# A streamed three-layer MLP: the first transfer brings W1 and x of tile 0 together

**Profile.** How to read it: one execution, slowest core, us unless ns; L and a number is a source line. 1 busy time by engine, 2 the same in 40 slices (tenths; PEclk the granted TensorE clock), 3 DMA queues, 4 the chain that set the end, 5 groups by cost and what they waited for, 6 DMA issues and landing times.

```text
span 100.6 us, 1570 instructions
## 1 busy us (share of the span) xinstructions
PE 95.9 (95%) x416; PEld 70.8 (70%) x416; DVE 72.5 (72%) x199; ACT 76.7 (76%) x101; POOL 0.2 (0%) x4
## 2 busy tenths in 40 slices
PE   5979999999999999999999999999999999999971
PEld 2327877777787777777777777777777777777830
DVE  1138778877777877887777787778877777778831
ACT  5138888888878887998878887889878887889720
POOL 0000000000000000000000000000000000000000
PEclk9999999999999999999999999999999999999997
DMA  3899999999999999999999999999999999995000
GB/s 88 323 421 425 440 414 429 429 429 410 432 421 429 418 425 418 436 421 410 432 421 429 418 418 425 436 421 410 432 425 425 418 418 425 432 412 207 0 0 7
DMA packets 4905, 37.81 MB, mean 376 GB/s; under 512 B 676, under 2 KB 808, under 8 KB 808
## 3 DMA queue, kind: packets, MB, share of 16 engines
q1 hardware_dynamic: 4904, 37.79, 90.4%
HBM read 37.79 MB, written 0.00 MB: 376 GB/s over the span
## 4 chain that ended last, share of the span: by engine, by line
PE 90%; DMA 5%; DVE 1%; ACT 1%; issue 0%; SPq 0%; ACTq 0%
PE h_ps L178 88%; DMA raw<-xw 5%; PE h_ps L191 1%; ACT h L301 1%; DVE x_r L234 0%; SPq L129 0%; PE y_ps L198 0%; DVE h L267 0%; DVE y L271 0%; ACTq L300 0%
## 5 line engine op out<-in xcount | busy, mean ns | idle before, releaser
L178 PE MATMUL h_ps<-x_r,w_lo 128*128 128x512 f32 x192 | 76.1, 396 | 0.7 <-DVE x_r L234 0.7
L178 PE MATMUL h_ps<-x_r,w_hi 128*128 128x512 f32 x192 | 75.3, 392 | 0.0
L234 DVE CAST x_r<-raw 128x512 fp32r<-128x512 f32 x96 | 37.8, 422 | 16.1 <-DMA raw<-xw 16.1
L178 PEld LDWEIGHTS h_ps<-x_r,w_lo 128*128 128x128 f32 x192 | 36.0, 187 | 16.4 <-DVE x_r L234 4.4
L295 ACT ACTIVATE low_copy<-raw 128x1536 bf16<-128x1536 uint16 x32 | 46.9, 1467 | 0.0
L237 DVE TENSOR_TENSOR w_lo<-raw,w_hi 128x256 fp32r<-128x256 f32 x96 | 37.7, 420 | 4.9 <-ACT w_hi L293 2.8
L293 ACT ACTIVATE w_hi<-raw 128x768 fp32r<-128x768 f32 x32 | 27.2, 849 | 17.7 <-DMA raw<-xw 17.7
L178 PEld LDWEIGHTS h_ps<-x_r,w_hi 128*128 128x128 f32 x192 | 36.1, 188 | 5.5
L295 ACT ACTIVATION_READ_ACCUMULATOR low_copy<-raw (+1 forms) x32 | 6.0, 187 | 0.0
L170 PE MATMUL h_ps<-zeros 128*128 128x512 bf16 x10 | 4.5, 634 | 0.0
L170 PEld LDWEIGHTS h_ps<-zeros 128*128 128x128 bf16 x10 | 1.5, 152 | 2.7 <-issue 2.7
(11 more groups left out here) (13 smaller groups left out, 2.0 us busy)
## 6 DMA issues: line engine op xcount, KB each, us to landing
raw<-xw SPq DMA_DIRECT2D x31, 1152.0 KB, 8.6
raw<-xw SPq DMA_DIRECT2D x1, 1024.0 KB, 8.4
raw_w<-xw SPq DMA_DIRECT2D x1, 128.0 KB, 2.2
held<-consts SPq DMA_DIRECT2D x1, 36.0 KB, 8.2
out<-y SPq DMA_DIRECT2D x1, 2.0 KB
```

Of the source, the lines that this page charges most:

```text
L178: last = nc.tensor.matmul(h1_ps[:, m, :], of_tile(w, s, t, m), x_r[:, s, t * NB:(t + 1) * NB], start=False, stop=False, skip_group_check=True)
L234: return nc.vector.tensor_copy(x_r[:, s, t * NB:(t + 1) * NB], raw_x(s, t, 1))
```

**Old kernel.**

- median of 3 runs: 102.24 us (102.16 to 102.39)
- profiled execution: 102.39 us, its span 100.6 us
- TensorE matmul busy: 95.9 us (95%), 416 instructions
- VectorE, ScalarE busy: 72.5 us (72%), 76.7 us (76%)
- read from HBM: 37.79 MB, mean 376 GB/s over the span
- chain that ended last: PE 90%, DMA 5%, others about 1% each or less
- first transfer, 128 KB: 2.2 us from issue to landing
- 31 transfers of 1152 KB: median 8.6 us from issue to landing

**Task.**

```python
# r_x (512, 12288), W1 (256, 12288), W2 (32, 256), Wout (1, 32), all float32
h1 = relu(dot(r_x, W1.T) + b1)
h2 = relu(dot(h1, W2.T) + b2)
out = dot(h2, Wout.T) + bout        # (512, 1)
```

**Change tried.** The array's block 0 now also holds, at its start, W1 of tile 0 (256 values a partition) and x of tile 0 (512 values). The buffer `raw_w0` and the ring become two parts of one buffer, `landing`, so that these 768 values land next to each other with one transfer of 128 rows of 3072 bytes. The second transfer brings the rest of block 1, rows of 7168 bytes instead of 9216. ScalarE waits for the first transfer before it rounds W1 of tile 0, and VectorE waits for it once more before the loop; inside the loop each group still waits for its `landed` semaphore first.

```diff
-        raw = sb("raw", [P, RING, T * (NB + H1)])
-        raw_w0 = sb("raw_w0", [P, H1])
+        landing = sb("landing", [P, H1 + RING * XW])
+        raw_w0 = landing[:, 0:H1]
+        raw = landing[:, H1:].rearrange("p (s c) -> p s c", s=RING)
...
-            sp.dma_start(raw_w0[:], xw[0][:, XC + (T - 1) * H1:]).then_inc(w0_landed, 16)
-            for s in range(RING):
+            sp.dma_start(landing[:, 0:H1 + NB], xw[0][:, 0:H1 + NB]).then_inc(tile0_landed, 16)
+            sp.dma_start(raw[:, 0, NB:], xw[1][:, NB:]).then_inc(landed[0], 16)
+            for s in range(1, RING):
                 load(0, s)
...
                                     in_slot(w_hi, RING - 1, T - 1).bitcast(F32), ALU.subtract)
+            dve.wait_ge(tile0_landed, 16)
             with dve.Fori(0, rounds) as r:
...
-            act.wait_ge(w0_landed, 16)
+            act.wait_ge(tile0_landed, 16)
...
     xw[:-1, :, XW - H1:] = wg[:, :, :H1]
+    xw[0, :, :H1] = wg[0, :, :H1]
+    xw[0, :, H1:H1 + NB] = xg[0, :, :NB]
```

More of the change, by code:

```diff
@@ L30, in bass_three_layer_mlp @@
     XC = T * NB
+    XW = T * (NB + H1)
     with ExitStack() as ctx:
@@ L72, in bass_three_layer_mlp @@
         landed = [sem(f"landed{s}") for s in range(RING)]
-        w0_landed = sem("w0_landed")
+        tile0_landed = sem("tile0_landed")
         consts_landed = sem("consts_landed")
@@ L151, in _ @@
                     sp.sem_inc(g_free, -1)
-                    sp.dma_start(raw_w0[:], xw[g][:, XC + (T - 1) * H1:]).then_inc(g_landed, 16)
+                    sp.dma_start(raw_w0, xw[g][:, XC + (T - 1) * H1:]).then_inc(g_landed, 16)
                     sp.dma_start(raw[:, 0, :], xw[g + 1]).then_inc(g_landed, 16)
@@ L252, in _ @@
             dve.wait_ge(w_hi_ready, 1)
-            nc.vector.tensor_tensor(in_slot(w_lo, RING - 1, T - 1), raw_w0[:],
+            nc.vector.tensor_tensor(in_slot(w_lo, RING - 1, T - 1), raw_w0,
                                     in_slot(w_hi, RING - 1, T - 1).bitcast(F32), ALU.subtract)
+            dve.wait_ge(tile0_landed, 16)
             with dve.Fori(0, rounds) as r:
@@ L302, in upper_halves @@
                                          bias=b1_sb[:, m:m + 1]).then_inc(h1_ready[m], 1)
-            act.wait_ge(w0_landed, 16)
-            nc.scalar.activation(in_slot(w_hi, RING - 1, T - 1), raw_w0[:], ACT.Copy).then_inc(w_hi_ready, 1)
+            act.wait_ge(tile0_landed, 16)
+            nc.scalar.activation(in_slot(w_hi, RING - 1, T - 1), raw_w0, ACT.Copy).then_inc(w_hi_ready, 1)
             for s in range(RING):
```

**Effect.** New time over old: 0.9975, so close to no change.

The changed kernel took 102.07 us (median of 21 runs, 101.94 to 102.22), the kernel before 102.27 us beside it (21 runs, 102.16 to 102.63). The ratio is 0.9975, 95% interval 0.9965 to 0.9985: a gain of 0.25%, or 102.27 x 0.0025 = 0.26 us (0.15 to 0.36); the two medians differ by 0.20 us.

What follows compares the result with a forecast made beforehand. The prediction took the stream of transfers to bound the kernel, the end being the last landing plus a fixed tail. Its sum was 102.24 - 0.35 = 101.89 us, predicted as 101.9 us, range 101.5 to 102.35.

Steps and rivals of the forecast that it cites:

- The transfers set the end: Whole kernel: the stream of transfers bounds it, 2.78 us a group; the end is the last landing plus a fixed tail.
- The term of the sum: Start of the stream, 2.5 to 4.0 us: of 0.62 us lost, a little over half, 0.35 us, is gained.
- the slower end that the prediction held possible: Stream start: second transfer's start-up comes again in full, added 256 KB run at 258 GB/s, 0.40 us more: 102.64 us; slower 0.10.
- The reason given for the pause: Between the first two transfers: the first is used up at once and the second issued after it; 264 KB short, 0.62 us.
- More rides with it, more is gained: First transfer: the 256 KB that now ride with it would fill most of the pause; 0.35 us counted on.
- The off-path parts: W1 of tile 0 lands later but has time until the first matmul at 7.16 us; casts, splits and matmuls unchanged.
- the dip: Stream between 2.5 and 4.0 us: 372 KB moved where the steady rate would give 636 KB, 0.62 us lost.

**Why the prediction was right, and where its size was off.**

**The transfers set the end: right.** The prediction took the time to be the last landing plus a fixed tail. With the change the first group lands 0.30 us earlier and the last 0.31 us earlier, and the gain in time is 0.26 us (0.15 to 0.36). Where two matmuls on zeros let the first product start 0.69 us later after the landing, the kernel still took 102.06 us, 0.36% below the kernel before, no less than the change's gain; had TensorE set the end, it would have lost some 0.4 us. In the profile of the changed kernel the ten warm-up matmuls on zeros took 493 ns each on average instead of 634; in that other run they took 634 again, with the same gain, so their speed has no part in it either.

**The main cause: the DMA engines lose less time at the start of the stream, and the last of them is done sooner.** Every transfer ends on each of the 16 engines with a write of 4 bytes, and the group has landed when all 16 are through. For the first group (block 1) the writes that end its last transfer start at these times (us from the span's start):

```
first transfer(s)                       mean of 16   latest   lag   execution
128 KB (the kernel before)                 5.86       6.33   0.47    102.39
384 KB (the change)                        5.59       6.01   0.42    102.07
384 KB, two matmuls on zeros added         5.62       5.97   0.35    102.01
384 KB in rows of 1024 bytes               5.74       6.12   0.38    102.33
128 KB, then 256 KB                        6.00       6.40   0.40    102.44
128 KB from a second queue                 5.80       6.37   0.56    102.43
256 KB                                     5.56       5.77   0.21    101.90
896 KB                                     5.82       6.01   0.19    102.12
```

The last column is the time of the profiled execution. With the change the engines are through 0.27 us earlier on average and the latest 0.32 us earlier, and the execution is 0.32 us shorter. In all eight kernels the execution's time less that of the latest write is 96.04 to 96.21 us, while the means go with it less well: with 896 KB the engines are on average hardly earlier than before, but more even. The lag of the latest engine is not caught up: before the change it is 0.47 us at the first group and 0.44 to 0.46 us at the next 30, with 896 KB 0.19 and 0.16 to 0.18.

What the engines lose is not work: by the median rows each has 3144 ns of it up to the first group's end, before and after, so neither the length of the rows nor the shorter second transfer saves anything. It is time with no row in hand and rows that run over their median. From the first row to 4.2 us that makes 0.93 us an engine before (0.30 without a row, 0.63 in slow rows) and 0.66 after (0.16 and 0.50). The same transfers with the two matmuls on zeros give 0.69 (0.09 and 0.60), so the sum repeats, but how the gain divides between the two does not. Before, rows ran slowly in the first transfer of 128 KB and again in the next: 15 of its first 108 rows were over 1.5 times the median of 347 ns, the longest 1373 ns. After, only the first transfer has slow rows (20 of 128); of 117 rows of the second none is over 1.5 times the median. That they come once instead of twice is no rule, though: with 256 KB first they came in both transfers, and that kernel was the fastest.

The runs bear the cause out. When the first transfer was cut back to 128 KB, with x behind it as a transfer of its own, slow rows came in the second and third and the kernel took 102.66 us, 0.41% above the kernel before. With 896 KB in the first transfer it took 102.11 us, 0.32% below, no more than with 384 KB; with 256 KB 101.91 us, 0.52% below. So from one queue, in long rows, a first transfer of 256 KB or more gained each time and one of 128 KB did not; that it is because the second is then waiting behind it was not shown.

**The term of the sum: too large, and near by two misses that partly cancel.** The prediction counted on 0.35 us, a little over half of the 0.62 us that the stream lost between 2.5 and 4.0 us, because "some of the pause is start-up of the second transfer and stays"; no row stood behind the half. More of it closed: with each row's bytes spread over its time, 201 KB more moved in that stretch, or 0.47 us at 424 GB/s. But the sum put nothing down for the start of the longer first transfer (only the slower end that the prediction held possible did, with 0.40 us), and that start is slower: 83 KB less from 1.5 to 2.5 us, 0.20 us. The two leave 118 KB, or 0.28 us, where 0.26 (0.15 to 0.36) were measured. The number came near partly by luck.

**The reason given for the pause: shown only in part.** The prediction read it as a first transfer "used up at once and the second, issued after it". With W1 of tile 0 issued from ScalarE's queue, at the same 0.74 us as the first group, nothing was gained: first landing at 6.73 us, ratio 1.0016. So the gain does not come from the earlier issue alone. That engines stood without a row is so (0.30 us each before, 0.16 after), but the larger part of the lost time, 0.63 us, was rows that were under way and slow. Whether the kernel with two queues failed because the first group's own long rows then met idle engines, or because two queues shared them, was not separated.

**More rides with it, more is gained: wrong as a rule.** The prediction tied the gain to the 256 KB that are added. 128 KB added brought at least as much (0.52% below the kernel before), 768 KB added no more (0.32%).

**The off-path parts: right.** W1 of tile 0 is taken at 4.19 instead of 2.97 us and its rest is formed from 4.64 us on, ahead of x at 6.38 us. The slower end that the prediction held possible (102.64 us: the dip in full, and slower rows in front of it) did not come: the slow first rows did, but most of the dip went.

**What stays open.** Why rows at the start of the stream are slow, why the engines differ in it, and whether a first transfer of 256 KB is really better than one of 384, no run here shows.

**What to carry to other kernels.**

Where a stream of transfers sets the end, its first two microseconds count in full: a shift of 0.30 us at the first landing was still 0.31 us after 32 groups. What counts there is the last of the DMA engines, not their mean: its lag lasted through the whole stream. A small transfer sent ahead on its own can cost more than its bytes, so try to let it carry a part of what follows it in the same rows, and try two or three sizes, since 256 KB were 0.20 us better here than 896 on the same chip. Look at the rate in stretches of half a microsecond before counting bytes: the dip there named the cost, though only runs told how much of it could be had. Where rows are long, such a stretch needs care, because a row counts where it starts.

The Trainium skill, page "DMA: Bandwidth & Descriptors", section "Rules for kernel authors", advises to join many small transfers into one large one. The direction agrees (the 384 KB as two transfers: 0.41% slower than the kernel before; as one: 0.25% faster), but larger was not always better (896 KB 102.11 us, 256 KB 101.91 us), and there the measurement decides.

**What the runs showed that was not expected.**

Rows of 1024 bytes took 46 ns against 121 ns for 3072 bytes, so the same 384 KB in short rows cost each engine, by an estimate from these medians, 1104 instead of 968 ns; that kernel kept little of the gain (102.26 us beside 102.06). And a 128 KB transfer that a second queue issued at the same moment as the first group landed 4.6 us after its issue instead of 2.2: W1 was taken at 5.36 us instead of 2.97.
